# Attention scores from two 64-row halves of the array

**Profile.** One profiled execution on the slowest core, in us unless ns is written; L12 is line 12 of the kernel. 1 busy time (PEld: TensorE's weight loads), 2 busy tenths in 40 slices (PEclk: granted clock), 3 DMA queues, 4 the chain that ended last, 5 costly groups with the idle time before them and its releaser, 6 DMA issues.

```text
span 841.2 us, 20449 instructions
## 1 busy us (share of the span) xinstructions
PE 738.7 (88%) x6144; PEld 665.2 (79%) x6145; DVE 561.5 (67%) x1215; ACT 363.6 (43%) x657; POOL 443.2 (53%) x584
## 2 busy tenths in 40 slices
PE   4999999999999934599999999999999999999300
PEld 4899999999999832288989999999999999898200
DVE  4899898998989758565555555555555555554195
ACT  2777777777777711122222222222222222222185
POOL 3677777777777623534444444444444444432287
PEclk9999999999999965589999999999999999999755
DMA  4233333233232110011111111111111111110494
GB/s 154 94 103 107 114 98 108 99 106 112 96 115 91 51 39 0 25 39 52 52 51 50 50 50 44 44 50 50 45 49 44 50 50 50 50 37 26 144 312 169
DMA packets 39874, 64.52 MB, mean 77 GB/s; under 512 B 5408, under 2 KB 30240, under 8 KB 39840
## 3 DMA queue, kind: packets, MB, share of 16 engines
q1 hardware_dynamic: 31632, 42.37, 15.7%
q0 software_dynamic: 7488, 20.46, 7.6%
q10 hardware_dynamic: 720, 1.26, 0.4%
HBM read 45.46 MB, written 18.61 MB: 76 GB/s over the span
## 4 chain that ended last, share of the span: by engine, by line
PE 87%; DVE 4%; issue 3%; POOL 2%; DMA 1%; ACT 1%; SPq 0%; DVEq 0%; POOLq 0%; ACTq 0%
PE ps_a L527 25%; PE ps_b L541 24%; PE ps_a L387 7%; PE ps_b L430 7%; PE ps_c L409 3%; PE ps_c L414 3%; PE ps_b L397 3%; PE ps_a L465 3%; PE ps_a L452 2%; PE ps_c L495 2%; PE ps_c L511 2%; PE ps_a L476 1%; PE ps_c L377 1%; PE ps_a L440 1%; PE ps_c L422 1%
## 5 line engine op out<-in xcount | busy, mean ns | idle before, releaser
L527 PE MATMUL ps_a<-area,w_hi 128*128 128x256 f16 x1248 | 208.8, 274 | 1.7 <-DVE area L792 1.7
L541 PE MATMUL ps_b<-w_hi,area 128*128 x1248 | 206.4, 273 | 0.0
L1052 POOL DMA_INDIRECT y_rows<-area x78 | 78.0, 1001 | 209.2 <-ACT area L937 197.3
L527 PE MATMUL ps_a<-area,w_lo 128*128 128x256 f16 x624 | 171.1, 274 | 0.0
L541 PE MATMUL ps_b<-w_lo,area 128*128 x624 | 170.1, 273 | 0.0
L932 ACT ACTIVATE area<-ps_a 128x512 f32<-128x512 f32 x156 | 93.2, 598 | 143.1 <-PE ps_a L527 141.7
L527 PEld LDWEIGHTS ps_a<-area,w_hi 128*128 x1248 | 122.8, 98 | 16.4 <-issue 2.1
L541 PEld LDWEIGHTS ps_b<-w_hi,area 128*128 128x128 f16 x1248 | 122.1, 98 | 14.1
L790 DVE TENSOR_SCALAR area<-ps_c 128x512 f16<-128x512 f32 x39 | 27.0, 692 | 151.7 <-PE ps_c L511 151.7
L802 DVE SCALAR_TENSOR_TENSOR area<-area 128x512 f16<-128x512 f32 x156 | 108.3, 694 | 5.4
L1042 POOL DMA_INDIRECT area<-xn_rows,area x78 | 77.7, 996 | 46.9 <-issue 35.9
(11 more groups left out here) (130 smaller groups left out, 1263.8 us busy)
## 6 DMA issues: line engine op xcount, KB each, us to landing
area<-weights SPq DMA_DIRECT2D x32, 512.0 KB, 3.3
w_hi<-y_rows SPq DMA_DIRECT2D x32, 256.0 KB, 4.6
resid<-x_in SPq DMA_DIRECT2D x32, 128.0 KB, 2.1
area<-ctx_t SPq DMA_DIRECT2D x32, 128.0 KB, 2.1
xn_rows<-area SPq DMA_DIRECT2D x32, 128.0 KB, 1.7
out<-w_lo SPq DMA_DIRECT2D x16, 256.0 KB, 2.7
area<-xn_rows,area POOLq DMA_INDIRECT x78
y_rows<-area POOLq DMA_INDIRECT x78
```

The source lines that it names most:

```text
L527: mm = pe.matmul(ps_h[:, q, (ic % 2) * SLOTS:(ic % 2 + 1) * SLOTS], w[:, bass.ds(first + (hc * I + ic * P), P)], r[b][:, hc, :], start=(n ...
L541: mm = pe.matmul(ps_y[:, b, v * D:(v + 1) * D], g[b][:, ic, v * P:(v + 1) * P], w[:, bass.ds(first + (EXPERT_COLS + ic * D), D)], start=(n ...
L1052: pool.indirect_dma_start(y_rows[:, :], bass.IndirectOffsetOnAxis(ap=didx[b][:, v:v + 1], axis=0), y_s[b][:, v * D:(v + 1) * D], None).the ...
```

**Old kernel.**

| what | before |
| --- | --- |
| time, median of 3 runs | 841.6 us (840.79 to 843.38) |
| span of the profiled execution | 841.2 us |
| PE busy | 738.7 us (88%) |
| PEld busy | 665.2 us (79%) |
| DVE busy | 561.5 us (67%) |
| ACT busy | 363.6 us (43%) |
| POOL busy | 443.2 us (53%) |
| L387, scores: matmuls | 62.8 us, x256 |
| L387, scores: weight loads | 47.2 us, x256 |
| L657, the keys' block-diagonal writes | 53.5 us, x128 |

**Computes.**

```python
B, S, H, dk, BLOCK_SIZE = 8, 512, 16, 16, 64      # model width 256
q = proj(layernorm(x), Wq, bq)                     # b, H, s, dk
k = proj(ctx, Wk, bk)
scores = jnp.einsum('bhqd,bhkd->bhqk', q, k) / jnp.sqrt(jnp.float32(dk))
scores = scores + mask                             # only inside a block of 64 tokens
attn = softmax(scores)
x = x + attn @ v @ Wo + bo
x = x + moe(layernorm(x))                          # top 2 of 8 experts, 256 -> 1024 -> 256
```

**Modification.** The block diagonal of the keys goes over two strips (one half of 64 partitions) in place of four. The scores are made by two matmuls for each chunk and block, one for each half, with 64 rows of contraction and 128 columns. The halves write to different PSUM banks. DVE writes the keys with one scalar_tensor_tensor for each chunk over all 128 partitions: add the bias, multiply by a 0/1 mask of the strip, so the zeros are written each time and the memset at the start is gone. The maximum and the subtraction read PSUM in the new order, with the same number of elements.

```diff
-C_ID, C_MASK, C_BQ, C_BK, C_BV, C_GATE, C_GATE_B, C_END = np.cumsum([0, P, 2, HC, HC, 2, HC * E, E]).tolist()
+C_ID, C_MASK, C_SMASK, C_BQ, C_BK, C_BV, C_GATE, C_GATE_B, C_END = np.cumsum([0, P, 2, 2, HC, HC, 2, HC * E, E]).tolist()
...
+    c[:, C_SMASK:C_SMASK + 2] = (p[:, None] // 32 % 2) == np.arange(2)[None]
...
-        k_bd = carve(HC * NB * STRIPS * BLOCK).rearrange("p (c b s k) -> p c b s k", c=HC, b=NB, s=STRIPS)
+        k_bd = carve(HC * NB * 2 * BLOCK).rearrange("p (c s b k) -> p c s b k", c=HC, b=NB, s=2)
...
-        ps_s = ps_a[:, 0:2, :].rearrange("p a (x s k) -> p (a x) s k", s=STRIPS, k=BLOCK)
+        ps_s = ps_a[:, 0:2, :].rearrange("p a (s x k) -> p (a s) x k", s=2, k=BLOCK)
...
-                    pe.wait_ge(k_r, STRIPS * (t + 1))
+                    pe.wait_ge(k_r, HC * (t + 1))
                     since(pe, sub_r, t)
                     for c in range(HC):
                         for n in range(NB):
-                            mm = pe.matmul(ps_s[:, c * NB + n, :, :].rearrange("p s k -> p (s k)"),
-                                           q_m[:, c, n].rearrange("p h q -> p (h q)"),
-                                           k_bd[:, c, n].rearrange("p s k -> p (s k)"), start=True, stop=True)
+                            for a in range(HALVES):
+                                r = slice(a * P // HALVES, (a + 1) * P // HALVES)
+                                mm = pe.matmul(ps_s[:, 2 * a:2 * a + 2, c * NB + n, :],
+                                               q_m[r, c, n].rearrange("p h q -> p (h q)"),
+                                               k_bd[r, c, :, n, :], start=True, stop=True)
                     mm.then_inc(s_ps, 1)
...
-            dve.memset(k_bd.rearrange("p c b s k -> p (c b s k)"), 0.0).then_inc(zeroed, 1)
...
-                    dve.tensor_reduce(row_max.rearrange("p (x s) -> p x s", s=STRIPS), ps_s, AX.X, ALU.max).then_inc(max_r, 1)
+                    dve.tensor_reduce(row_max.rearrange("p (s x) -> p s x", s=STRIPS), ps_s, AX.X, ALU.max).then_inc(max_r, 1)
...
-                    dve.tensor_tensor(prob.rearrange("p (s x k) -> p x s k", s=STRIPS, k=BLOCK), ps_s,
-                                      row_max.rearrange("p (x s) -> p x s", s=STRIPS).unsqueeze(3).to_broadcast([P, HC * NB, STRIPS, BLOCK]),
+                    dve.tensor_tensor(prob.rearrange("p (s x k) -> p s x k", s=STRIPS, k=BLOCK), ps_s,
+                                      row_max.rearrange("p (s x) -> p s x", s=STRIPS).unsqueeze(3).to_broadcast([P, STRIPS, HC * NB, BLOCK]),
                                       ALU.subtract).then_inc(sub_r, 1)
...
-                    for s in range(STRIPS):
-                        r = slice(32 * s, 32 * s + 32)
-                        dve.tensor_tensor(k_bd[r, :, :, s, :], ps_k[r].rearrange("p c (b k) -> p c b k", b=NB),
-                                          bk_s[r].unsqueeze(2).unsqueeze(3).to_broadcast([32, HC, NB, BLOCK]), ALU.add).then_inc(k_r, 1)
+                    for c in range(HC):
+                        dve.scalar_tensor_tensor(k_bd[:, c].rearrange("p s b k -> p s (b k)"), ps_k[:, c, :].unsqueeze(1).to_broadcast([P, 2, P]),
+                                                 bk_s[:, c:c + 1],
+                                                 cst[:, C_SMASK:C_SMASK + 2].unsqueeze(2).to_broadcast([P, 2, P]),
+                                                 ALU.add, ALU.mult).then_inc(k_r, 1)
```

More of the change, by code:

```diff
@@ L30 @@
 STRIPS = 4
+HALVES = 2
 NB = P // BLOCK
@@ L367, in _ @@
             pe.wait_ge(small_in, 16)
-            pe.wait_ge(zeroed, 4)
+            pe.wait_ge(zeroed, 3)
             def step(j, u):
@@ L405, in step @@
                     since(pe, qb_r, t)
-                    since(pe, k_r, STRIPS * t)
+                    since(pe, k_r, HC * t)
                     for c in range(HC):
@@ L568, in _ @@
             dve.memset(v_x[1], 0.0).then_inc(zeroed, 1)
-            dve.memset(k_bd.rearrange("p c b s k -> p (c b s k)"), 0.0).then_inc(zeroed, 1)
-            dve.wait_ge(zeroed, 3)
+            dve.wait_ge(zeroed, 2)
             for b in range(2):
@@ L846, in _ @@
             act.wait_ge(small_in, 16)
-            act.wait_ge(zeroed, 4)
+            act.wait_ge(zeroed, 3)
             def step(j, u):
```

**Outcome.** The kernel now needs 2.2% less time.

| | before | after |
| --- | --- | --- |
| median time | 842.01 us, 4 runs (840.79 to 843.38) | 823.26 us, 4 runs (822.32 to 824.11) |
| ratio, 95% interval | | 0.9778 (0.9762 to 0.9794) |
| span of the profiled execution | 841.2 us | 822.2 us |
| L387 / L391, scores, in the chain | 1.73 us for 8 passes | 1.09 us for 16 passes |
| one step of the attention stage, mean of 21 | 8.77 us | 8.26 us |

The account below looks back on a forecast made before the run. It took TensorE to bound the attention stage: 0.87 us a step from overlapping halves, less up to 0.3 us for shape changes, likely some 22 us over 32 steps, giving 820 us, range 812 to 842 us.

Parts of the forecast that it names:

- TensorE sets the pace, so a shorter score group shortens every step: Attention stage: TensorE busy all 105.00 us, waits chained by its matmuls alone; step 8.70 us, scores 1.73 us of it.
- The halves run side by side: Scores, sixteen passes of 128 columns: overlapping halves save 0.87 us a step, 28 us over 32 steps; without overlap nothing.
- The cost of the two changes of shape: Before and behind the scores: a full pipeline wait of about 0.16 us each, so 0.3 us a step.
- likely gain of 22 us: Attention stage: 0.55 to 0.87 us saved a step, some 22 us over 32 steps.
- VectorE's relief moves nothing by itself: Key writes, four of 418 ns become two of 411 ns: about 0.85 us less VectorE work, no gain alone.
- It keeps VectorE from taking over the pace: Attention stage: shorter key writes hold VectorE's work, about 7.1 us a step, below TensorE's new step of some 8.0 us.
- TensorE's new step of some 8.0 us: Attention stage: forecast TensorE step with the scores in halves, down from 8.70 us.
- The forecast of 7.1 us of VectorE work a step: Attention stage: VectorE's work falls from 7.9 us to about 7.1 us a step through two key writes for four.
- The way to end slower, halves one after the other with both changes of shape, 847 us: Scores: halves don't overlap and shape changes cost up to 0.3 us a step, about 847 us; chance of slower 0.18.

**Why the prediction was right.**

The main cause of the measured gain is that score matmuls on different 64-row halves of the array run side by side when they stand next to each other in the instruction stream. With the same instructions ordered so that one half follows the other, the kernel took 841.3 us, as before the change (842.0 us), in place of 823.3 us.

**TensorE sets the pace, so a shorter score group shortens every step: right.** TensorE was busy for all of 105 us in the middle of the stage, before and after, and the step went from 8.77 to 8.26 us.

**The halves run side by side: right, and completely.** A pair starts within 7 ns; sixteen more passes cost 0.90 us, measured by issuing the scores twice, against 1.73 us for the full-height passes. The prediction gave 0.87 us a step for full overlap; before its once-a-step cost it is 1.74 - 0.90 = 0.84 us. One thing was not varied by itself: the halves write to two PSUM banks in turn. Where the full-height scores of the kernel before go from one bank to the other, the gap from pass to pass is 216 ns as everywhere, so the bank alone gives no overlap there.

**The cost of the two changes of shape, put at up to 0.3 us a step: near, a little low, and the term that was mis-sized in the sum.** It measured 0.34 us: 0.20 us inside the scores (from the first pair to the second are 213 ns instead of 112, and the next group starts 202 ns after the last pair instead of about 110), 0.08 us ahead of them and 0.06 us in the transposes behind. The prediction counted a wait of 0.16 us at each change for the matmuls that still run, and nothing for weight loads. At the entry the first load of a half starts 2 ns ahead of its matmul, where with full rows it starts 107 ns ahead, so there the load isn't hidden. The prediction's likely gain of 22 us took about 0.7 us a step, and it gave 0.55 us as the least; measured were 0.51 us. The Trainium skill (TensorEngine Tiling (Array Packing), Key Properties) says that a change of the tiling mode drains the engine. The trace has a longer gap there, 203 ns from the last row transpose's start to the first score matmul's with the halves and 109 ns with full rows; but that transpose takes 273 ns, so the score matmul starts some 70 ns before its end, and a wait until the array is empty is not shown (the ends of matmuls are modelled in a trace).

**The time.** Forecast 820 us, measured 823.3 us. Of the 19.0 us between the profiled spans the 29 full steps brought 14.8 us. The filling of the pipeline brought 1.5 us and its drain 1.3 us, more together than the 1.5 us that three more steps would. The last 1.3 us came in the expert stage, with no changed instruction: its first stretch at a granted clock of 0.50 took 3.47 us instead of 5.66. The prediction had 32 steps of about 0.7 us and none of this. Steps alone give 32 x 0.51 = 16.3 us, so that the time came out this near is in part luck: the terms that it left out made up for a step's gain that it put too high.

**VectorE's relief moves nothing by itself: nearly right.** With two key writes in place of four and the old scores, the kernel took 840.0 against 841.9 us, with the step unmoved at 8.77 us; the 1.9 us came outside the full steps, most of it where the pipeline fills, and the prediction missed them. **It keeps VectorE from taking over the pace: right, though not by the prediction's own sums, and it mattered more than that one clause says.** The prediction compared VectorE's work with TensorE's new step of some 8.0 us; the 7.9 us of the old key writes would have been below that too. With the scores in halves and the four old key writes, the kernel took 830.0 us: a step of 8.48 us, with VectorE busy for 99.58 us of 105 and TensorE waiting in most steps for rows that VectorE writes, which made the mean step 0.22 us longer than in the changed kernel. VectorE's work was 8.04 us a step there, so it held TensorE back before its work was as long as the 8.26 us step. So 11.9 us of the gain come from the halves alone, 1.9 us from the keys alone, and some 5 us only with both. The forecast of 7.1 us of VectorE work a step came out as 7.24 us, as the new write is 470 ns in the mean and not 411 and the full steps took 7.97 us of VectorE before. The Trainium skill (TensorEngine Tiling (Array Packing), PSUM Bottleneck) warns that tiling speeds up TensorE but not the reading of PSUM, which may then become the bottleneck. The 830.0 us fit this, as VectorE, which reads the scores and the keys from PSUM among its other work, did not get faster with TensorE; the share of the PSUM reads was not measured apart.

**The way to end slower, halves one after the other with both changes of shape, 847 us: it did not happen by itself, and its price was too high.** The 847 us don't follow from the cost beside them either: 0.3 us in each of 32 steps is 9.6 us, which would give up to 852 us. Forced by the order of the loops, it took 841.3 us, with a step of 8.80 us against 8.77: the scores took 1.64 us in place of 1.74, as the two halves still overlap by about three passes where they meet, and that paid for most of the 0.14 us on their neighbours.

**What to carry to other kernels.**

Where a block-diagonal operand pads the contraction of a matmul with zeros, smaller row groups save passes' time only if matmuls on different groups stand next to each other in the stream: put the loop over the groups innermost. Price the gain as half the group's time less a fixed cost for entering and leaving the shape (0.34 us here), so it pays for long runs of small matmuls. An estimate from these numbers: each full-height pass of 256 columns saves 216 - 112 = 104 ns, so the cost is paid back between the third and the fourth pass. And look at the engine that stands second before shortening the first: here 6.7 of the 18.7 us of gain were there only because VectorE's work was cut at the same time, and it was in the way before its work was as long as TensorE's.

**What the runs showed of the hardware.**

- With all score matmuls of the first half ahead of all of the second in the program, a matmul that by its duration (373 ns, not 272) and its place in the row of starts is the first of the second half started 0.555 us into the scores, while three of the first half, ahead of it in the program, started only at 0.661, 0.772 and 0.884 us. The trace doesn't name the half, so this is inferred: in program order two matmuls of one half would have started 7 ns apart, where elsewhere two of one half are some 110 ns apart. Then matmuls on different row groups needn't start in program order. The Trainium skill (TensorE: Matmul & The Clock Gate, The mechanism) has them start in order of the program; in this trace, so read, they don't. The kernel with neighbouring halves can't show it, as its pairs are in order either way.
- Weight loads on the two halves overlap as the matmuls do: their starts lie 7 ns apart, and a pair of loads of 128 fp32 columns and a pair of passes fit into the same 112 ns that a single one takes on one half.
- At a change between 128-row and 64-row matmuls the weight load isn't hidden: the first load starts 2 ns ahead of its matmul, against 107 ns with full rows, and both changes together cost 0.34 us.
- A saving in one stage gave 1.3 us in another that wasn't touched, as the moment at which TensorE came back to its full clock shifted against the work. The six profiled kernels bear this out. Their expert stage began with 2.9, 3.5, 3.5, 4.8, 5.7 and 6.0 us at the granted clock of 0.50, and took 483.1, 483.2, 483.4, 484.0, 484.5 and 484.6 us from its first matmul to the end, in the same order; the shortest of them is that of the kernel with the scores issued twice, the slowest of all. So this part doesn't belong to the change, and may come out otherwise after any edit ahead of it.
